# Merging the projection stage of a second attention into the attention itself, with stacks written from SBUF to SBUF

**Profile.** One profiled execution on the slowest core, in us unless ns is written; L12 is line 12 of the kernel. 1 busy time (PEld: TensorE's weight loads), 2 busy tenths in 40 slices (PEclk: granted clock), 3 DMA queues, 4 the chain that ended last, 5 costly groups with the idle time before them and its releaser, 6 DMA issues. The chain is left out here.

```text
span 1439.1 us, 26567 instructions; the slowest of 8 cores (1433.5 to 1439.1 us)
## 1 busy us (share of the span) xinstructions
PE 1301.1 (90%) x10152; PEld 703.4 (49%) x10152; DVE 1055.8 (73%) x1912; ACT 870.7 (61%) x1395; POOL 258.9 (18%) x243
## 2 busy tenths in 40 slices
PE   3599829999999999999968789999999999989999
PEld 2455316777777777777645123333333333323444
DVE  5599837777777777777646779888898888823763
ACT  2589816666666666666624016666666667676552
POOL 3834333232322222222060000000000000000000
PEclk9799969999999999999977559999999999999999
DMA  9666579777778687876129920000000000001000
GB/s 219 240 192 223 181 202 206 165 171 167 168 163 173 157 178 158 177 160 145 49 64 225 187 74 1 7 1 7 7 1 7 1 18 18 1 7 28 6 6 12
DMA packets 136134, 150.11 MB, mean 104 GB/s; under 512 B 61920, under 2 KB 131496, under 8 KB 134600
## 3 DMA queue, kind: packets, MB, share of 16 engines
q1 hardware_dynamic: 135144, 147.64, 42.5%
q10 hardware_dynamic: 864, 0.77, 0.2%
HBM read 58.06 MB, written 31.31 MB: 62 GB/s over the span
## 5 line engine op out<-in xcount | busy, mean ns | idle before, releaser
L1665 DVE TENSOR_REDUCE maxima_of_parts<-max_ps 128x1 f32<-128x448 f32 x686 | 385.1, 616 | 48.7 <-PE max_ps L1550 41.3
L1688 ACT ACTIVATE weights<-s_ps 128x768 f32<-128x768 f32 (+1 forms) x400 | 308.6, 823 | 146.8 <-PE s_ps L1565 146.6
L948 DVE CUSTOM_DVE_ANT_1 minus_logits<-logits_ps,bias_table 128x784 f32<-128x784 f32 x196 | 189.8, 969 | 79.1 <-PE logits_ps L826 79.1
L1550 PE MATMUL max_ps<-k_stack,q_stack 96*128 96x448 bf16 (+1 forms) x728 | 240.3, 380 | 6.2 <-PEq L1178 5.9
L1057 ACT ACTIVATE probs<-minus_logits,minus_max 128x784 f32<-128x784 f32 x196 | 185.6, 947 | 88.5 <-DVE minus_max L948 88.5
L1565 PE MATMUL s_ps<-q_stack,k_stack 99*128 99x384 bf16 (+1 forms) x800 | 198.8, 335 | 6.7 <-ACT weights L1688 6.1
L1577 PE MATMUL sums_ps<-weights,values 128*32 128x384 f32 (+1 forms) x1600 | 175.5, 511 | 0.3 <-ACT weights L1688 0.3
L707 DVE COPY probs_turned<-turned_ps 128x512 f32<-128x512 f32 x196 | 135.3, 690 | 49.1 <-PE turned_ps L850 49.1
L850 PE MATMUL turned_ps<-identity_w,probs 128*128 128x128 f32 x1176 | 163.6, 275 | 1.3 <-ACT probs L1057 0.9
L1550 PEld LDWEIGHTS max_ps<-k_stack,q_stack 96*128 96x128 bf16 (+1 forms) x728 | 66.8, 97 | 177.1 <-DVE maxima_of_parts L1665 133.4
L850 PEld LDWEIGHTS turned_ps<-identity_w,probs 128*128 128x128 f32 x1176 | 133.7, 141 | 32.3 <-issue 23.7
(11 more groups left out here) (219 smaller groups left out, 1528.8 us busy)
## 6 DMA issues: line engine op xcount, KB each, us to landing
k_window_stack<-k_window_parts SPq DMA_DIRECT2D x294, 196.0 KB, 5.0
scratch_samples<-samples_sb SPq DMA_DIRECT2D x8, 2401.0 KB, 9.9
samp<-scratch_samples SPq DMA_DIRECT2D x49, 392.0 KB, 4.4
off_w_taps<-in_off_w_taps SPq DMA_DIRECT2D x14, 504.0 KB, 4.9
bias_table<-in_bias_table SPq DMA_DIRECT2D x1, 5408.0 KB, 41.2
q_window_stack<-scratch_qw_parts SPq DMA_DIRECT2D x42, 112.0 KB, 5.0
k_stack<-scratch_k_parts SPq DMA_DIRECT2D x42, 112.0 KB, 4.6
patch<-in_patches SPq DMA_DIRECT2D x4, 882.0 KB
```

What stands on the lines that cost most here:

```text
L948: dve.tensor_tensor_reduce(out=logit[:, g].rearrange("p (h r c) -> p h r c", h=2, c=RS), in0=wide_bank("logits", n, g)[:, :, 0:HS].rearran ...
L1550: last = pe.matmul(bank[size * place_of:size * place_of + size, 0:ROWT], qs[u][0:KD, j, first:first + size], ks[u][0:KD, j, keys], start=T ...
L1665: dve.tensor_reduce(most[:, half, i, kc:kc + 1], bank[:, 0:ROWT], AX.X, ALU.max).then_inc(max_out, 1)
L1688: act.activation(prob[:, k % RING, :, 0:width], sps[s % 2][:, :, 0:width], ACT.Exp, scale=float(HC ** -0.5)).then_inc(weights_ok, 1)
```

**Starting point.**

| | before |
|---|---|
| median of 3 runs | 1440.77 us (1438.93 to 1443.6) |
| profiled execution, its own time | 1440.84 us |
| its span, slowest core (core 3) | 1439.1 us |
| busy PE, DVE, ACT, POOL (share of span) | 90%, 73%, 61%, 18% |
| first instruction of `project` | 730.9 us into the span |
| first `maxima` matmul, first `logits` matmul | 802.9 us, 852.4 us |

**Task.**

```python
def _L1_attn_ref(x, Wq, Wk, Wv, Wo, bo):          # x: tokens after _ln_t
    H, DH = (8, 16)
    q, k, v = x @ Wq, x @ Wk, x @ Wv
    split = lambda t: t.reshape(b, n, H, DH).transpose(0, 2, 1, 3)
    q, k, v = (split(q), split(k), split(v))
    sim = jnp.einsum('bhid,bhjd->bhij', q, k) * SCALE
    attn = jax.nn.softmax(sim, axis=-1)
    out = jnp.einsum('bhij,bhjd->bhid', attn, v)
    out = out.transpose(0, 2, 1, 3).reshape(b, n, H * DH)
    return out @ Wo + bo

def _ln_t(v, eps=1e-05):
    m = jnp.mean(v, axis=-1, keepdims=True)
    s = jnp.var(v, axis=-1, keepdims=True)
    return (v - m) / jnp.sqrt(s + eps)

t = _to_tokens(x)                                  # 3136 tokens of 128 channels per image
t = t + _L1_attn_ref(_ln_t(t), Wq, Wk, Wv, Wo, bo)
t = t + _L1_ffn_ref(_ln_t(t), ...)
```

**Change tried.**

`project` is gone as a stage of its own; its work opens `attend`. Parts go from SBUF straight into the stacks (`parts` to `kept.ks` and `kept.qs`), with the columns of Wq and Wk reordered on the host so that the 128 channels of a part lie in the order (channel, head), and each term on every sixth partition. Values are copied from PSUM into their place in SBUF; for that, values of 128 keys at a time are made as soon as those keys are normed. Queries are no longer normed by themselves: two matmuls over the normed tokens of either half, with Wq scaled by 1 or 0, add up to the core's own queries. Keys are taken in the order 0, 3, 4, 1, 2, 5, 6, with the first tile of queries after four of them. Banks of PSUM fall from two each to one for variances, products and values; `parts` has three buffers in place of two. The third part and the choice of the own tokens move from DVE to POOL. The rows of ones come from DRAM in place of a memset on POOL. Block 0's maxima go key tile by key tile, and the pacing rule of later maxima loses one of its two terms.

```diff
+        KEY_ORDER = (0, 3, 4, 1, 2, 5, 6)
+        products = [("k", n) for n in range(4)] + [("q", 0)] + [("k", n) for n in range(4, KEY_TILES)] + [("q", i) for i in range(1, QTILES)]
...
+        steps = [("max", 0, half, i, kc) for kc in KEY_ORDER[:-1] for half in range(2) for i in range(len(tiles_of(0)[half]))]
...
+        remains = w1[:, 0:2 * ROWT].rearrange("p (r t) -> p r t", r=2)
+        std = w1[:, 2 * ROWT:2 * ROWT + ROWT // 2].rearrange("p (r t) -> p r t", r=2)
+        wqh = w1[:, 3 * ROWT:3 * ROWT + SHARES * C].rearrange("p (s c) -> p s c", s=SHARES)
+        parts = w2.bitcast(BF16)[:, 0:PARTS * 3 * ROWT].rearrange("p (r k t) -> p r k t", r=PARTS, k=3)
...
+        mean_ps, var_ps, qk_ps, value_ps = [sps[0][:, i] for i in range(2)], ups, sps[1][:, 0], sps[1][:, 1]
...
-                        soon = -(-(needed - ahead) // left) if left > 0 else needed - ahead
-                        some = min(max(soon, paced(g, kt) - paced(g, kt - 1)), len(every) - ahead)
+                some = min(-(-(needed - ahead) // left) if left > 0 else needed - ahead, len(every) - ahead)
...
             @block.sync
             def _(sp):
-                def stack_keys(n):
-                    _, first, width, _ = tiles[n]
-                    sp.wait_ge(parts_stored[n % 2], DMA * (n // 2 + 1))
-                    for term, (_, kp) in enumerate(TERMS):
-                        sp.dma_start(kept.ks[HC * term:HC * term + HC, :, :, first:first + width].rearrange("c u h t -> c (u h) t"),
-                                     d["k_parts"][kp][:, first:first + width].rearrange("(g c) t -> c g t", c=HC)).then_inc(kept.k_in, DMA)
+                sp.dma_start(kept.ks[KD:KM].rearrange("r u h t -> r (u h t)").bitcast(F32), d["pairs_of_ones"]).then_inc(ones_in, DMA)
+                for p, (what, n) in enumerate(products):
+                    sp.wait_ge(third_part, p + 1)
+                    for term, (qp, kp) in enumerate(TERMS):
+                        if what == "k":
+                            sp.dma_start(kept.ks[term:KD:len(TERMS), :, :, columns(n)].rearrange("c u h t -> c (u h) t"),
+                                         parts[:, p % PARTS, kp]).then_inc(stacked(what, n), DMA)
+                        else:
+                            sp.dma_start(kept.qs[term:KD:len(TERMS), :, :, QW * n:QW * n + QW].rearrange("c u h t -> c (u h) t"),
+                                         parts[:, p % PARTS, qp, 0:QW]).then_inc(stacked(what, n), DMA)
...
             @block.gpsimd
+                def third(p):
+                    what, _ = products[p]
+                    width = width_of(what)
+                    pool.wait_ge(second_part, p + 1)
+                    pool.tensor_tensor(parts[:, p % PARTS, 2, 0:width], remains[:, p % 2, 0:width], parts[:, p % PARTS, 1, 0:width],
+                                       ALU.subtract).then_inc(third_part, 1)
...
+                pool.tensor_scalar(t_own[:], t[:, 0:OWN], half_of[:, 0:1], None, ALU.mult).then_inc(own_ok, 1)
+                pool.tensor_scalar(second_half, t[:, OWN:], half_of[:, 1:2], None, ALU.mult).then_inc(own_ok, 1)
+                pool.wait_ge(own_ok, 2)
+                pool.tensor_tensor(t_own[:], t_own[:], second_half, ALU.add).then_inc(own_ok, 1)
...
             @block.tensor
+                def multiply(p):
+                    what, n = products[p]
+                    if p:
+                        pe.wait_ge(rest_ok, p)
+                    if what == "k":
+                        pe.wait_ge(normed, n + 1)
+                        last = pe.matmul(qk_ps[:, 0:ROWT], wqk[:, 1], ln[:, columns(n)], start=True, stop=True)
+                    else:
+                        pe.wait_ge(wqh_ok, SHARES)
+                        for s in range(SHARES):
+                            last = pe.matmul(qk_ps[:, 0:QW], wqh[:, s], ln[:, OWN * s + QW * n:OWN * s + QW * n + QW],
+                                             start=(s == 0), stop=(s == SHARES - 1))
+                    last.then_inc(qk_mm, 1)
+
+                def values(n):
+                    if n:
+                        pe.wait_ge(val_out, n)
+                    for i, kt in enumerate(values_of[n]):
+                        missing = kt * C - key_of(kt)
+                        last = pe.matmul(value_ps[missing:C, C * i:C * i + C], ln[:, kt * C:min(kt * C + C, PIX)], wv[:],
+                                         start=True, stop=True)
+                    last.then_inc(val_mm, 1)
...
+                for p, (what, n) in enumerate(products):
+                    multiply(p)
+                    if what == "k":
+                        if n + 2 < KEY_TILES:
+                            mean_of(n + 2)
+                        if n + 1 < KEY_TILES:
+                            spread(n + 1)
+                        values(n)
+                        if n + 2 < KEY_TILES:
+                            variances(n + 2)
+                pe.wait_ge(ones_in, DMA)
+                for what, *which in plan:
+                    if what == "max":
+                        maxima(*which)
...
             @block.scalar
+                def first(p):
+                    width = width_of(products[p][0])
+                    act.wait_ge(qk_mm, p + 1)
+                    if p >= PARTS:
+                        act.wait_ge(stacked(*products[p - PARTS]), len(TERMS) * DMA)
+                    act.activation(parts[:, p % PARTS, 0, 0:width], qk_ps[:, 0:width], ACT.Copy).then_inc(first_part, 1)
...
-        for stage in (project, attend, experts):
+        for stage in (attend, experts):
```

More of the change, by code:

```diff
@@ L1425, in attend, with key_of, covered @@
         WIDE = max(width for _, _, width in blocks)
+        KEY_ORDER = (0, 3, 4, 1, 2, 5, 6)
+        products = [("k", n) for n in range(4)] + [("q", 0)] + [("k", n) for n in range(4, KEY_TILES)] + [("q", i) for i in range(1, QTILES)]
+        product = {what: p for p, what in enumerate(products)}
+        def key_of(kt):
+            return min(kt * C, PIX - C)
+        def covered(kt, n):
+            return all(x // ROWT in KEY_ORDER[:n + 1] for x in (kt * C, min(kt * C + C, PIX) - 1))
+        values_of = [[kt for kt in range(KT) if covered(kt, n) and not (n and covered(kt, n - 1))] for n in range(KEY_TILES)]
+        assert sum(values_of, [])and all(len(kts) <= 4 and kts == list(range(kts[0], kts[-1] + 1)) for kts in values_of)
         def whole_of(g):
@@ L1457, in attend, with last_of_half @@
         TILES = max(len(half) for g in range(NB) for half in tiles_of(g))
+        def last_of_half(g, half):
+            return max(k for x, k in place.items() if x[:3] == ("max", g, half))
         qs, ks = [kept.qs[:, u] for u in range(2)], [kept.ks[:, u] for u in range(2)]
+        weights = kept.weights
+        half_of, mean, quarter, wqk, wv, w_in = weights.half, weights.mean, weights.quarter, weights.wqk, weights.wv, weights.loaded
+        t, t_own = kept.t, kept.t_own
         vs = [m.sb(f"values{u}", [C, KT, HG, 2 * HC]) for u in range(2)]
@@ L1486, in attend, with columns, stacked, width_of @@
         assert last_of[1] < NB - 1 and blocks[-1][1] >= (gates.TILES - 1) * gates.EW
-        def paced(g, kt):
-            return int(kt * (blocks[g][2] + 50) * PACE)
-        def key_of(kt):
-            return min(kt * C, PIX - C)
+        def columns(n):
+            return slice(KEY_ORDER[n] * ROWT, KEY_ORDER[n] * ROWT + ROWT)
+        def stacked(what, n):
+            return k_in[KEY_ORDER[n]] if what == "k" else q_in[n]
+        def width_of(what):
+            return ROWT if what == "k" else QW
+        START = place["turn", 0, 1] + 1
+        plan = [("max", k) for k in range(START)] + [("logits", 0, s) for s in range(2)]
+        ahead = START
+        for g in range(NB):
+            follows = g + 1 < NB
+            needed = place["turn", g + 1, 1] + 1 if follows else len(every)
+            for kt in range(1, KT):
+                left = KT - SPARE - kt
+                some = min(-(-(needed - ahead) // left) if left > 0 else needed - ahead, len(every) - ahead)
+                for part, share in enumerate(((some + 2) // 3, (some + 1) // 3, some // 3)):
+                    if part < 2:
+                        plan.append(("logits", g, 2 * kt + part))
+                    else:
+                        plan.append(("sums", g, kt - 1))
+                    plan += [("max", k) for k in range(ahead, ahead + share)]
+                    ahead += share
+                if not follows and kt in GATE_STEPS:
+                    plan.append(("gate", kt))
+            if follows:
+                plan.append(("logits", g + 1, 0))
+            plan.append(("sums", g, KT - 1))
+            if follows:
+                plan.append(("logits", g + 1, 1))
+        assert ahead == len(every)
         with nc.Block() as block:
@@ L1520, in _ @@
             def _(pool):
+                pool.memset(eps[:], LN_EPS).then_inc(eps_set, 1)
```

(134 more changed lines are left out.)

381 lines of the change are left out of this document (98 added, 283 removed).

**Forecast.** Projection, then VectorE's reductions, set the end; later blocks are bound by TensorE. Projection ends near 785, plus 45 + 2 gives logits at 832 instead of 852.4, 20 us saved: 1420 us, range 1411 to 1430.

**After the run.** Faster: a run takes 1.4% less time than it did.

The changed kernel takes 0.9864 of the time of the kernel before (95% interval 0.9831 to 0.9897): 1420.7 us beside the 1440.24 us that the kernel before, timed with it, has as its median. Its two undisturbed runs read 1419.93 and 1422.43 us; in two further runs one die had a granted clock of 0.79 and 0.89 against 0.95 on the other, and they are left out. The span of the slowest core fell from 1439.1 to 1418.0 us.

A forecast was written before the change was run, and what follows sets the result against it.

The forecast's parts named there:

- The projection was to take 44 us instead of 63, from 741 to 785: Projection before block 0's maxima: seven key tiles at 27 us and four query tiles at 16 us, from 741, end near 785.
- Key tiles were put at 3.9 us: Projection: key tiles keep their chain from product to variance, so about 3.9 us each, 27 us for seven.
- The reductions were to stay, 45 + 2 us: Block 0's maxima on VectorE: the 84 reductions stay as they are and follow the projection at once, 785 + 45 + 2.
- The forecast first logits at 832: End of the changed stretch: first logits start at 832 us, where they stood at 852.4, so 20 us are saved.
- A query tile was to cost 3.2 to 4.9 us: Projection: two products of 1.67 us each, then copy and subtraction in one bank; 16 us for four query tiles.
- The stacks, 7.2 MB, were to take 31 us at 230 GB/s: Stack writes during the projection: 7.2 MB at 230 GB/s take about 31 us, below the compute's pace.
- The hold-ups before the change were put down to full DMA engines: Old projection: 11 tiles took 55 us instead of about 42, because stores, values and stacks fill the DMA engines, 1.09 busy.
- The change was to win by removing both the way through DRAM and the drain: Projection up to the first maxima: the change removes the way through DRAM and the drain; 20 us saved in all.
- Moves to POOL and the simpler pacing were to count as nothing: Work moved to POOL and simpler pacing of later maxima: counted as nothing, since later blocks are bound by TensorE.
- Slower, if scattered SBUF writes landed slowly, 7 us a tile: Projection: six scattered writes hold each tile 7 us, tiles end near 818, logits 865, time 1454 us; slower had chance 0.04.

**Why the prediction was right.**

The forecast was 1420 us, 1411 to 1430, faster; measured were 1420.7 us. The direction, the place and the size were right. Not all the reasons were, and that the middle of the range was hit owes something to luck.

**Main cause of the outcome.** Block 0's reductions begin 52.4 instead of 72.9 us after the projection starts, and of these 20.5 us only 1.4 are lost again later. 16.1 of them are won up to the last query product, 4.4 behind it (medians of the eight cores: 16.5 and 4.2). The largest share comes from SyncE's queue: the DMA work that stood in it between the stacks is gone. With parts and values put back through DRAM the kernel took 0.9944 of the time before instead of 0.9864, 11.5 us more, and the last query product came 9.1 us later; the values alone make 6.2 us (0.9907), the parts alone 2.9 (0.9884, within the noise). The second cause is that no stage ends between the projection and the maxima. With TensorE waiting for all stacks before the first maxima, as it must where a separate stage writes them directly, the kernel took 0.9936, 10.4 us more. But the stage's end of the kernel before was cheaper than this wait, since it waited for stores only: 7.6 us from the last query product to the first maxima (median of the cores 8.1), against 2.8 (1.5) in the changed kernel and 14.0 (14.5) with the wait put in. By the first reduction, which is what counts, it accounts for the 4.4 us.

The third cause is the rest of the change. With parts and values through DRAM again, the last query product still came 57.5 us after the projection's start, 7.0 us before the 64.5 of the kernel before (median of the cores: 6.8). These 7.0 us come from the queries taken from the keys' normed tokens, the third part buffer, the work on POOL or the PSUM banks; no run tells them apart. They are probably too few, and the 11.5 too many, because the way put back through DRAM carried 14 value stores instead of seven and loads to every sixth partition, six of which took 3.75 us to issue at the end of the projection where the old ones took 2.66. With the DRAM ways and a wait for stores and stacks both put back, the kernel took 1.005. That doesn't show that nothing else counted: its last query product came 8.2 us earlier than in the kernel before, and from there to the first maxima it took 25.1 us instead of 7.6 (medians 21.6 and 8.1).

**The projection was to take 44 us instead of 63, from 741 to 785.** It took 42.4 us from the first key product (738.79) to the first reduction (781.17). Key tiles were put at 3.9 us; in the middle they came every 3.78, but the step behind the first was 6.1 us and the one behind the last 2.3, so the sum is better than its terms.

**The reductions were to stay, 45 + 2 us.** The 84 reductions took 45.1 us in both kernels, and from the first reduction to the first logits both needed 48.7 us, 1.7 more than forecast. The forecast first logits at 832 for a start at 731 are 101 us in; they came 101.1 us in, because the projection was 1.6 us shorter than forecast. That the two misses cancel is luck.

**A query tile was to cost 3.2 to 4.9 us: two products at the half clock, a copy and a subtraction in one bank.** The size was right for three of the four (the first took 2.8 us), the reason not. The two products took 1.58 and 1.61 us in two of the last three tiles and 2.98 in one; what set the 4.4 and 3.9 us between these tiles was ScalarE waiting 1.6 and 2.2 us for a part buffer, and that buffer was waiting for six stack DMAs to be issued.

**The stacks, 7.2 MB, were to take 31 us at 230 GB/s, below the compute's pace.** This step failed. It priced the stacks by bytes on the DMA engines. But all of them are issued by SyncE one after the other at 0.66 us each, 4.0 us for the six of a tile, which is above the 3.78 us of a key tile: 36 of them left without a gap in the last 24 us, with the DMA engines 0.60 busy. With the values' 14 stores put back at an eighth of their bytes, 5.0 of the 6.1 us stayed by which the full stores delayed the first logits (by the kernels' times, 3.5 of 6.2 us). The Trainium skill, "DMA: Bandwidth & Descriptors", section "Issuing engines are not separate DMA queues", says that starting DMAs from several engines saves only the sequencer's issuing time, usually small against the transfer. Here that time, small for one DMA (0.66 us against 2.3 us to landing), became the pace because 66 stood in one line.

**The hold-ups before the change were put down to full DMA engines.** This is neither shown nor refuted. In the kernel before the engines were 1.09 busy when the tiles were held up, and a store of parts that landed 2.7 us after its issue at 745 to 755 us landed 6.6 to 7.2 us after it at 780 to 790; but SyncE's queue was full then, too, and no run separates the two there.

**The change was to win by removing both the way through DRAM and the drain.** They were put side by side as if either would pay. The direct way alone doesn't. In the kernel before, writing the stacks directly, with a third part buffer and the values still through DRAM, took 1.0002 of the time: the last product came 5.4 us earlier, and the end of the stage, which now had to wait for the landing of all query stacks, came 6.3 us later after it (medians of the cores: 3.3 and 5.8). The direct way pays only where the reductions can start ahead of the last stacks. The forecast in effect gave 12 us to the tiles (55 down to 43) and 8 to the drain; by the traces it was 16.1 up to the last query product and 4.4 behind it.

**Moves to POOL and the simpler pacing were to count as nothing, later blocks being bound by TensorE.** For the later blocks nothing contradicts it: the stretch behind the first logits became 1.4 us longer, not shorter. For the projection it leaves out some 7 us that the DRAM way and the drain don't account for, as said above; how much of them is POOL's is open.

**Slower, if scattered SBUF writes landed slowly, 7 us a tile.** They don't: a stack DMA of 112 KB lands 2.3 us after its issue (median of 42), where the one from DRAM took 4.6. The Trainium skill, "DMA: Bandwidth & Descriptors", section "Anatomy of one DMA — SWDGE (gpsimd) path", gives a fit of 2.0 us and the bytes at 436 GB/s, made for DMAs issued from GpSimd; for 112 KB that is an estimate of 2.3 us, and the trace agrees, though these are issued by SyncE.

**What stays open.** Queries from the keys' normed tokens, the third part buffer, the single PSUM banks, the order of keys and the work on POOL were not run alone. Together they are worth about 7 us up to the last query product; how much of that each gives, and how much of it would have reached the end of the kernel without the merging, no run shows.

**What to carry to other kernels.**

Where a stage ends only to hand its results to the next, ask what the next stage needs first, and let it start on that: here the first reductions needed only stacks long landed, and with direct stacks a wait for the others would have cost 10 us. Making transfers faster inside a stage that waits for all of them at its end may bring nothing. Count DMAs in a queue as well as bytes: the number of issues times the issue time, per tile, belongs beside the compute chain of a tile. And when a cost is put back to price it, compare the trace with the kernel before as well as with the changed one: here the wait that was put back was 14.0 us long where the old one was 7.6, and the time alone would have credited the old stage's end with about twice its price.

**What the runs showed of the hardware.**

Issuing a strided stack DMA on SyncE took 0.62 to 0.69 us each from SBUF, whether the DMA engines were 0.52 or 0.70 busy, and an eighth of the bytes in a value store saved only a tenth of its issue time (0.53 instead of 0.59 us). Loads of the same size from DRAM took 0.44 us each at the end of the old projection, into neighbouring partitions (2.66 us for six), and 0.63 into every sixth partition (3.75 us for six). That the order of the partitions makes the difference is likely, as the direct DMAs to every sixth partition cost as much, but no run changed it alone.

DMA sections of the pages of the profile show the landing times, before:

```profile
k_stack<-scratch_k_parts SPq DMA_DIRECT2D x42, 112.0 KB, 4.6
```

after:

```profile
k_stack<-w SPq DMA_DIRECT2D x42, 112.0 KB, 2.3
```

with the values alone put back through DRAM:

```profile
k_stack<-w SPq DMA_DIRECT2D x42, 112.0 KB, 2.4
```

and with the parts alone put back through DRAM:

```profile
k_stack<-scratch_k_parts SPq DMA_DIRECT2D x42, 112.0 KB, 4.1
```

The same bytes into the same stacks land in little more than half the time when they come from SBUF, and stores of values to DRAM beside them hardly matter.
